# Attention query-key product from four split f32r products, an earlier chain start, a moved x3 bank turn and a third sig buffer

**Profile.** How to read it: one execution, slowest core, us unless ns; L and a number is a source line. 1 busy time by engine, 2 the same in 40 slices (tenths; PEclk the granted TensorE clock), 3 DMA queues, 4 the chain that set the end, 5 groups by cost and what they waited for, 6 DMA issues and landing times.

```text
span 1703.4 us, 30675 instructions
## 1 busy us (share of the span) xinstructions
PE 1670.7 (98%) x7957; PEld 1369.3 (80%) x7957; DVE 1292.6 (76%) x2997; ACT 829.1 (49%) x1477; POOL 989.5 (58%) x1126
## 2 busy tenths in 40 slices
PE   5999999999999999999999999999999999999998
PEld 4888888888878888888878788888878788888886
DVE  8888888888757777777777777777777777777765
ACT  2111111111136566666666666666656666665654
POOL 5666666665415555565555556566555556556555
PEclk9999999999999999999999999999999999999999
DMA  3001001100024555555564655565555555565463
GB/s 98 28 29 29 29 29 29 29 20 10 16 49 113 130 126 114 135 133 120 119 138 114 135 128 119 116 148 114 128 122 129 119 138 123 119 131 132 113 137 81
DMA packets 170270, 164.70 MB, mean 97 GB/s; under 512 B 77604, under 2 KB 106012, under 8 KB 170240
## 3 DMA queue, kind: packets, MB, share of 16 engines
q1 hardware_dynamic: 170240, 164.35, 42.2%
HBM read 149.82 MB, written 14.45 MB: 96 GB/s over the span
## 4 chain that ended last, share of the span: by engine, by line
PE 92%; DVE 3%; issue 2%; POOL 1%; ACT 1%; DMA 1%; POOLq 0%; SPq 0%; DVEq 0%; ACTq 0%
PE x_ps L1199 7%; PE x_ps L1193 7%; PE x_ps L1203 7%; PE x_ps L1207 7%; PE x_ps L1200 7%; PE x_ps L1194 7%; PE u_ps L1046 7%; PE u_ps L1048 7%; PE u_ps L1047 7%; PE y_ps L1235 6%; PE y_ps L1232 6%; PE y_ps L1233 6%; PE u_ps L1068 3%; PE ta_ps L1055 2%; PE pa L1132 2%
## 5 line engine op out<-in xcount | busy, mean ns | idle before, releaser
L537 POOL TENSOR_TENSOR scaled<-sig,cbb 128x512 f32<-128x512 f32 (+1 forms) x512 | 648.5, 1274 | 490.2 <-ACT sig L678 441.5
L983 DVE TENSOR_TENSOR x_ps<-x_ps,scaled 128x512 f32<-128x512 f32 (+1 forms) x512 | 350.8, 688 | 269.2 <-POOL scaled L537 266.3
L684 ACT ACTIVATE hid_hi<-x_ps 128x512 fp32r<-128x512 f32 (+1 forms) x544 | 322.3, 592 | 244.5 <-DVE x_ps L983 240.8
L678 ACT ACTIVATE sig<-x_ps 128x512 f32<-128x512 f32 (+1 forms) x544 | 322.2, 592 | 191.5 <-PE x_ps L1203 152.5
L989 DVE TENSOR_TENSOR hid_lo<-x_ps,hid_hi 128x512 fp32r<-128x512 f32 (+1 forms) x544 | 365.0, 671 | 27.1 <-ACT hid_hi L684 25.4
L1193 PE MATMUL x_ps<-x_hi,w_hi 128*128 128x512 f32 (+1 forms) x544 | 226.2, 416 | 0.6 <-ACT sig L678 0.5
L583 ACT ACTIVATE at_hi<-ta_ps 128x512 fp32r<-128x512 f32 x63 | 37.7, 598 | 375.9 <-PE t_ps L1057 375.9
L1199 PE MATMUL x_ps<-x_hi,w_hi 128*128 128x512 f32 (+1 forms) x544 | 213.6, 393 | 3.9 <-DVE hid_lo L989 3.8
L1235 PE MATMUL y_ps<-hid_lo,w_hi 128*128 128x512 f32 (+1 forms) x544 | 210.5, 387 | 0.3 <-DVE hid_lo L989 0.3
L1203 PE MATMUL x_ps<-x_lo,w_hi 128*128 128x512 f32 (+1 forms) x544 | 210.6, 387 | 0.0
L1194 PE MATMUL x_ps<-x_hi,w_lo 128*128 128x512 f32 (+1 forms) x544 | 210.4, 387 | 0.0
(11 more groups left out here) (148 smaller groups left out, 2415.9 us busy)
## 6 DMA issues: line engine op xcount, KB each, us to landing
cbb<-routing_weights SPq DMA_DIRECT2D x240, 512.0 KB, 6.1
chunk<-ffw SPq DMA_DIRECT2D x16, 408.0 KB, 3.2
cbb<-routing_weights SPq DMA_DIRECT2D x14, 384.0 KB, 5.0
h_tokens<-h_sb SPq DMA_DIRECT2D x63, 64.0 KB, 1.5
h_attended<-h SPq DMA_DIRECT2D x32, 126.0 KB
h2c<-h_attended SPq DMA_DIRECT2D x60, 64.0 KB, 2.3
out<-y_sb SPq DMA_DIRECT2D x60, 64.0 KB, 3.6
h_tok<-h_tokens SPq DMA_DIRECT2D x30, 126.0 KB
```

The source lines that it names most:

```text
L537: nc.gpsimd.tensor_tensor(scaled[:, q % 2, 0:w], sig[:, q % 2, 0:w], cbb[:, k % 2, (q - 2) % BATCH, 0:w], ALU.mult).then_inc(s_sc, 1)
L684: nc.scalar.activation(hid_hi[:, k, 0:width(g)], x3_ps[:, X3_SLOT[q], 0:width(g)], ACT.Copy).then_inc(s_hi, 1)
L983: nc.vector.tensor_tensor(hid, hid, factor, ALU.mult).then_inc(s_h, 1)
```

**Timings so far.**

| what | value |
|---|---|
| median of 3 runs | 1705.86 us (1705.62 to 1705.94) |
| profiled execution | 1705.21 us, span 1703.4 us |
| TensorE busy | 1670.7 us, 98% of the span |
| VectorE, ScalarE, GpSimd busy | 1292.6, 829.1, 989.5 us |
| TensorE's share of the chain that ended last | 92% |
| granted TensorE clock | 0.998 of full speed |
| stretch 860.40 to 937.00 us, one group period: TensorE busy | 76.36 of 76.60 us |
| query-key product of one group in the chain of waits (two passes in f32) | 0.86 us |
| step from one f32r product of 512 columns to the next, undisturbed | 0.227 us |
| `y_sb` addition of `finish` on GpSimd | 1.30 us |
| `scaled` multiplication on GpSimd | 1.29 us |

**Task.**

```python
h = tok(x, tok_W, tok_b)                       # (128, 63, 128): signatures @ W.T + b
h = h + attn(layernorm(h), Wq, Wk, Wv)
h = h + ffn(layernorm(h), w_gate, w1, w2, w3, w_sg, w_su, w_sd)

def attn(x, Wq, Wk, Wv):
    q = einsum('bnd,hd->bnh', x, Wq)
    k = einsum('bnd,hd->bnh', x, Wk)
    v = einsum('bnd,od->bno', x, Wv)
    attn = softmax(einsum('bqh,bkh->bqk', q, k), axis=1)
    return einsum('bqk,bko->bqo', attn, v)

def ffn(x, ...):                               # 64 experts of 64 hidden, top 6, and a shared one of 256
    scores = x @ w_gate.T
    comb = softmax over the top 6 scores of each token, 0 elsewhere
    x1 = silu(einsum('td,eid->tei', x, w1))
    x3 = einsum('td,eid->tei', x, w3)
    y = einsum('tei,eid->ted', x1 * x3, w2)
    return einsum('ted,te->td', y, comb) + silu(x @ w_sg.T) * (x @ w_su.T) @ w_sd.T
```

**Patch.**

- The attention's product with `qk_sb`, one f32 matmul of 512 columns, becomes four f32r matmuls of a high and a low part of both operands. ScalarE makes `xnT_hi` and VectorE `xnT_lo` once per group (not for group 0), and `qk_hi`, `qk_lo` once.
- HEAD goes from 7 to 6, and the first steps of the chain (var1 to xnT) stand one pair sooner. `finish` moves from pair 6 to pair 5 with HEAD.
- The list of x3 banks is turned: from pair 6 on banks q % 4 of the index q-6 in place of (q+3) % 4. The pair waited for is now q-4 in pairs 0 to 2, q-3 in pairs 3 to 8, long past in pair 9, q-4 from there on.
- `sig` and `scaled` have three buffers in place of two.

```diff
-HEAD = 7
+HEAD = 6
...
-        sig = sb("sig", [P, 2, CW])
-        scaled = sb("scaled", [P, 2, CW])
+        sig = sb("sig", [P, SIG_SLOTS, CW])
+        scaled = sb("scaled", [P, SIG_SLOTS, CW])
...
             def scale(g, q):
...
-                after(pool, s_h, n - 1)
+                after(pool, s_h, last_use(SIG_SLOT, g, q))
...
                 if name == "xnT":
                     act.wait_ge(s_pe, g * 8 + 1)
                     nc.scalar.activation(xnT[:].rearrange("p a b -> p (a b)"), pa[:], ACT.Copy).then_inc(s_ac, 1)
+                    if not (isinstance(g, int) and g == 0):
+                        nc.scalar.activation(xnT_hi[:], pa[:], ACT.Copy).then_inc(s_nhi, 1)
...
             def silu(g, q):
...
-                if q in (2, 3):
-                    after(act, s_h, n - 1)
+                u = q - last_gap(SIG_SLOT, q)
+                if 0 <= u < 2:
+                    after(act, s_h, g * NQ + u + 1)
                 else:
-                    after(act, s_sc, g * (NQ - 2) + q - (1 if q < 2 else 3))
+                    after(act, s_sc, g * (NQ - 2) + (u - 1 if u > 0 else u + 1))
...
+                if name == "xnT_lo" and not first:
+                    dve.wait_ge(s_nhi, g)
+                    nc.vector.tensor_tensor(xnT_lo[:], pa[:], xnT_hi[:].bitcast(F32), ALU.subtract).then_inc(s_nlo, 1)
...
+                elif name == "pe_pT":
+                    pe.wait_ge(s_qk, 4)
+                    pe.wait_ge(s_nlo, g)
+                    nc.tensor.matmul(pa[:], qk_hi[:], xnT_hi[:], start=True, stop=False)
+                    nc.tensor.matmul(pa[:], qk_lo[:], xnT_hi[:], start=False, stop=False)
+                    nc.tensor.matmul(pa[:], qk_lo[:], xnT_lo[:], start=False, stop=False)
+                    nc.tensor.matmul(pa[:], qk_hi[:], xnT_lo[:], start=False, stop=True).then_inc(s_pe, 1)
...
-X3_SLOT = [0, 1, 2, 0, 1, 2] + [(q + 3) % X3_SLOTS for q in range(NQ - 6)]
-
+X3_SLOT = [0, 1, 2, 0, 1, 2] + [q % X3_SLOTS for q in range(NQ - 6)]
+
+SIG_SLOTS = 3
+SIG_SLOT = [0, 1, 0, 1] + [q % SIG_SLOTS for q in range(NQ - 4)]
...
-RUN = {"tail": 8, "append": 30, "var1": 7, "rstd1": 8, "xn1": 9, "pe_xnT": 11, "xnT": 11, "pe_pT": 12, "pT": 12,
+RUN = {"tail": 8, "append": 30, "var1": 6, "rstd1": 7, "xn1": 8, "pe_xnT": 10, "xnT": 10, "xnT_lo": 10, "pe_pT": 12, "pT": 12,
```

More of the change, by code:

```diff
@@ L164, in audio_tower @@
         x_lo = sb("x_lo", [P, CW], F32R)
+        xnT_hi = sb("xnT_hi", [P, PT * P], F32R)
+        xnT_lo = sb("xnT_lo", [P, PT * P], F32R)
         cbb = sb("cbb", [P, 2, BATCH, CW])
-        sig = sb("sig", [P, 2, CW])
-        scaled = sb("scaled", [P, 2, CW])
+        sig = sb("sig", [P, SIG_SLOTS, CW])
+        scaled = sb("scaled", [P, SIG_SLOTS, CW])
         xn = sb("xn", [P, PT, D])
@@ L200, in audio_tower @@
         hid_lo = sb("hid_lo", [P, HID_SLOTS, CW], F32R)
+        qk_hi = sb("qk_hi", [P, D], F32R)
+        qk_lo = sb("qk_lo", [P, D], F32R)
         rep = sb("rep", [P, 2, BATCH, P])
@@ L264, in audio_tower @@
         s_tail = sem("s_tail")
+        s_nhi = sem("s_nhi")
+        s_nlo = sem("s_nlo")
         s_xr = sem("s_xr")
@@ L278, in after, with last_gap @@
                 eng.wait_ge(s, value)
-        def last_use(slots, g, q):
+        def last_gap(slots, q):
             d = 1
@@ L284, in last_use @@
                 d += 1
-            return g * NQ + q - d + 1
+            return d
+        def last_use(slots, g, q):
+            return g * NQ + q - last_gap(slots, q) + 1
         def wait_apart(eng, s, value, place):
@@ L534, in scale @@
                     pool.wait_ge(s_cbb[k % 2], 32 * (g * (NBATCH // 2) + k // 2 + k % 2))
-                after(pool, s_h, n - 1)
+                after(pool, s_h, last_use(SIG_SLOT, g, q))
                 w = width(g)
-                nc.gpsimd.tensor_tensor(scaled[:, q % 2, 0:w], sig[:, q % 2, 0:w], cbb[:, k % 2, (q - 2) % BATCH, 0:w],
+                j = SIG_SLOT[q]
+                nc.gpsimd.tensor_tensor(scaled[:, j, 0:w], sig[:, j, 0:w], cbb[:, k % 2, (q - 2) % BATCH, 0:w],
                                         ALU.mult).then_inc(s_sc, 1)
@@ L672, in silu @@
                 act.wait_ge(s_x1, n + 1)
-                if q in (2, 3):
-                    after(act, s_h, n - 1)
-                else:
-                    after(act, s_sc, g * (NQ - 2) + q - (1 if q < 2 else 3))
-                nc.scalar.activation(sig[:, q % 2, 0:width(g)], x1_ps[:, q % 2, 0:width(g)], ACT.Silu).then_inc(s_silu, 1)
+                u = q - last_gap(SIG_SLOT, q)
+                if 0 <= u < 2:
+                    after(act, s_h, g * NQ + u + 1)
+                else:
+                    after(act, s_sc, g * (NQ - 2) + (u - 1 if u > 0 else u + 1))
+                nc.scalar.activation(sig[:, SIG_SLOT[q], 0:width(g)], x1_ps[:, q % 2, 0:width(g)], ACT.Silu).then_inc(s_silu, 1)
             def high_part(g, q):
@@ L719, in _ @@
             act_step(0, "combT")
+            nc.scalar.activation(qk_hi[:], qk_sb[:], ACT.Copy).then_inc(s_qk, 1)
             pairs(0, range(EARLY, HEAD), prev=False)
@@ L961, in dve_step @@
                                             ALU.mult).then_inc(s_dv, 1)
-            NAMES = ("var1", "xn1", "sub", "v", "h2", "var2", "xn2", "top", "gsub", "taken", "comb")
+            NAMES = ("var1", "xn1", "xnT_lo", "sub", "v", "h2", "var2", "xn2", "top", "gsub", "taken", "comb")
             def x_low(g):
@@ L977, in hidden @@
                     dve.wait_ge(s_silu, n + 1)
-                    factor = sig[:, q % 2, 0:width(g)]
+                    factor = sig[:, SIG_SLOT[q], 0:width(g)]
                 else:
                     dve.wait_ge(s_sc, g * (NQ - 2) + q - 1)
-                    factor = scaled[:, q % 2, 0:width(g)]
+                    factor = scaled[:, SIG_SLOT[q], 0:width(g)]
                 hid = x3_ps[:, X3_SLOT[q], 0:width(g)]
@@ L1029, in _ @@
             replicate(3)
+            dve.wait_ge(s_qk, 3)
+            nc.vector.tensor_tensor(qk_lo[:], qk_sb[:], qk_hi[:].bitcast(F32), ALU.subtract).then_inc(s_qk, 1)
             pairs(0, range(EARLY + 1, HEAD), prev=False)
@@ L1150, in pe_step @@
                     transpose_group(xn, pa, g, DV["xn1"]).then_inc(s_pe, 1)
-                if name == "pe_pT":
-                    pe.wait_ge(s_ac, g * 8 + AC["xnT"])
+                if name == "pe_pT" and isinstance(g, int) and g == 0:
+                    pe.wait_ge(s_ac, AC["xnT"])
                     nc.tensor.matmul(pa[:], qk_sb[:], xnT[:].rearrange("p a b -> p (a b)"), start=True,
                                      stop=True).then_inc(s_pe, 1)
+                elif name == "pe_pT":
[5 more added lines that the diff above has]
+                    nc.tensor.matmul(pa[:], qk_hi[:], xnT_lo[:], start=False, stop=True).then_inc(s_pe, 1)
                 if name == "pe_score":
```

**Predicted.** The prediction took TensorE to bound the kernel from about 480 us on, busy for 76.36 us of a 76.60 us group period. Its terms were 1705.9 - 8 + 1 + 18 = about 1716 us, range 1706 to 1722.

**After the run.** The kernel needs nearly the same time, 0.33% more.

| | before | after |
|---|---|---|
| median of 7 runs each | 1705.62 us (1703.88 to 1706.98) | 1710.74 us (1710.36 to 1712.42) |
| ratio | | 1.0033, 95% interval 1.0022 to 1.0045 |
| span of the profiled execution | 1703.4 us | 1709.9 us |

The kernel became 0.33% slower. The interval of the ratio stands for 3.8 to 7.7 us.

A forecast was written before the change was run, and what follows sets the result against it.

The forecast's parts named there:

- TensorE's products bound the kernel: From about 480 us on, TensorE was taken as the bound, busy for 76.36 us of a 76.60 us group period.
- the turn's waits: At x3_hi of pairs 0 and 1, 0.54 us lost per turn; the turned banks give back about 8 us over 15 turns.
- The new wait at pair 8: x3_hi(8) waits for low_part(5), held back by var1: about 1.2 us in each of 15 groups, 18 us.
- The move of `finish` on GpSimd: finish, one pair ahead, delays scaled(6) on GpSimd by about 0.35 us.
- The four f32r products: In the attention's query-key product on TensorE: 0.91 us for 0.86 before, about 1 us more over all groups.
- the third sig buffer: The third buffer was to shorten no TensorE wait that could be found; no gain was counted.

**Why the time rose, and how far the prediction had it.**

**The main cause.** In the changed kernel TensorE waits once in each group, at the x3 product of pair 8, for VectorE's low part of pair 5. The wait is 1.19 us, and with the slow start behind it the step of pair 8 (from its first x1 matmul to that of the next pair) grows by 1.30 us, from 2.04 to 3.34. Three moves meet there. The turned list of x3 banks makes pair 8 reuse the bank of pair 5, three pairs back, where it was four. The earlier start of the chain puts the layer norm's statistics (var1, 1.20 us on VectorE) right ahead of that low part. And `finish`, moved from pair 6 to pair 5 with HEAD, delays the scaling of pair 6 on GpSimd, and so the product on VectorE ahead of var1. With the low part taken ahead of var1 and nothing else altered in the changed kernel, the step of pair 8 fell by 1.15 us and the kernel took 1700.64 us, for 1710.74. With `finish` alone moved back it fell by 0.31 us (1707.18 us). With the old banks and all the rest of the change it fell by all of 1.30 us (1704.78 us).

**What the change gained, and where it went.** The turned banks free the group's turn (pairs 0 and 1, where TensorE waited twice before the change), 0.815 us in each of 15 turns, 12.2 us. The banks alone, on the kernel before, took 1691.97 us, 13.5 us less than that kernel in the same comparison (1705.49 us); the trace shows 11.3 us of it in the loop over the groups. The change as a whole has this gain too, its turn is as short, and gives back more than it at pair 8.

**The steps of the prediction.**

- That TensorE's products bound the kernel was right. The period of a group is 75.94 us and not 76.60, which was a stretch a little longer than one; TensorE is busy for 75.70 us of it.
- That the turn's waits would go was right; the size was wrong. I counted the two gaps, 0.40 and 0.14 us, and forecast 8 us; the turn gave 15 x 0.815 = 12.2 us. What I left out is what follows a gap: before the change the step after each of the two late matmuls took 0.33 and 0.34 us where 0.227 is undisturbed, 0.21 us more in each turn, and some 0.06 us more were in the steps behind.
- The new wait at pair 8, 1.2 us from the rows of before, was measured as 1.19 us. Its price was forecast as 18 us; the steps of pair 8 sum to 14 x 1.298 + 1.25 in the first group + 0.22 in the last = 19.6 us. The difference is the slow step after the wait, and the last group, where `finish` makes a wait without var1.
- The move of `finish` on GpSimd was given 0.35 us of the wait in each group; moved back alone it freed 0.31 us.
- The four f32r products were to cost 1 us in all. They cost nothing: in the changed kernel pairs 12 and 13 take 5.692 us with them, and 5.699 us with the f32 product put back (1712.26 us for 1710.74). The Trainium skill, page "FP8 and Floating Point Precision", section "TensorE Precision Notes", says that a true FP32 product is four passes through the array, high and low parts crossed. These runs agree: one f32 product and four f32r ones fill the same time.
- That the third sig buffer shortens no wait of TensorE was right: with two the steps are the same within 0.006 us, and the kernel took 1712.13 us.
- Not foreseen: pairs 10 to 13 got 0.07 us shorter in each group, since the transposes no longer wait for `xn` (4.1 us in all before); with the f32 product put back they stayed 0.07 us shorter, so it is not the product. The delay at pair 8 gives `xn` its time: once that delay was taken away by putting the low part ahead of var1, the transposes waited 8.0 us.

**The sum.** The forecast's terms, 8 us less, 1 and 18 us more, add up to 11 us more, 1716.9 us; I put them down as about 1716 us. Measured was 5.1 us more. The rise was forecast with its cause, and twice too large. The turn gave 12.2 us and not 8, the products cost nothing in place of 1 us, and pairs 10 to 13 gave another 1.0 us; the steps at pair 8 cost 1.6 us more than forecast, which hid a part of these misses. From the first x1 matmul of the first group to that of the last pair the traces show 1198.27 us before and 1205.44 after, 7.2 us more: -12.2 at the turns, +19.6 at pair 8, -1.0 in pairs 10 to 13 of groups 1 to 14, and +0.8 in the first group outside pair 8, which I didn't follow further. The 2 us between 7.2 and 5.1 are not explained by a mechanism; both numbers lie within the interval (3.8 to 7.7 us), and the point where the loop starts differs from execution to execution, 491.2 to 495.5 us in the eight traces.

**What to carry to other kernels.**

When a rotation of buffers is shifted, the tight spot is moved and not removed: list for each index how many steps back its buffer was last used, and look at what else stands in the in-order queue of the engine that frees it, at each tight index. Here distance three was free in the plain pairs (in pair 7 the low part ended at 1034.24 us and the x3 product that needs its bank began at 1034.75, 0.5 us to spare), and it cost 1.3 us at pair 8, with 1.2 us of side work put in front of the release and `finish` delaying the product that this side work stands behind. A change that carries a good part and a bad part shows only their sum; run the parts alone before it is judged, as here the banks alone took 13.5 us off, and the whole change added 5.1.

**What the runs showed of the hardware.**

- A wait of TensorE costs more than its gap. Wherever an x3 product starts late in these traces, the matmul behind it starts 0.33 to 0.35 us later, not 0.227, though nothing is waited for. Two gaps of 0.54 us together cost 0.815 us. What goes with the slow start is the late weight load, and not the late matmul: with the low part put ahead of var1, the x3 product of pair 8 starts 0.24 us behind the matmul ahead of it, almost undisturbed, but its weight load had waited, and the next start is 0.34 us behind; it is so in 13 of 15 groups. In both cases the late load starts together with its own matmul and the next load 0.11 us behind it, where undisturbed it starts together with the matmul. The changed kernel, and then the one with the low part first:

```profile
1037.98 0.19 PEld L1226 LDWEIGHTS x_ps<-x_hi,w_hi 128*128 128x128 f32 x1 [1.45 <-DVE hid_lo L1007]
1038.09 0.19 PEld L1227 LDWEIGHTS x_ps<-x_hi,w_lo 128*128 128x128 f32 x1
```

```profile
1031.58 0.19 PEld L1226 LDWEIGHTS x_ps<-x_hi,w_hi 128*128 128x128 f32 x1 [0.27 <-DVE hid_lo L1007]
1031.69 0.19 PEld L1227 LDWEIGHTS x_ps<-x_hi,w_lo 128*128 128x128 f32 x1
```

```profile
1031.34 0.39 PE L1230 MATMUL x_ps<-x_lo,w_hi 128*128 128x512 f32 x1
1031.58 0.51 PE L1226 MATMUL x_ps<-x_hi,w_hi 128*128 128x512 f32 x1
1031.92 0.40 PE L1227 MATMUL x_ps<-x_hi,w_lo 128*128 128x512 f32 x1
```

  The Trainium skill, page "TensorE: Matmul & The Clock Gate", section "Back-to-back issue gap", says that the spacing of matmuls in a real kernel is set by the weight loads and the matmuls together. These traces agree: the weight load took 0.19 us and the undisturbed step 0.227 us, at a granted clock of 1.00, and a late load alone made a step of 0.34 us. Why the load behind a late one starts 0.11 us later is not shown.
- A f32 matmul of 512 columns holds TensorE for as long as four f32r matmuls of the same size, and its cost lies in two places. With the f32 product put back, the next matmul starts 0.45 us after it, and the one behind that another 0.64 us later, where 0.227 is undisturbed; together that is 0.86 us more than one undisturbed step. Four f32r matmuls take 4 x 0.227 = 0.91 us. Counted by pairs, the first half falls into pair 12 and the second into pair 13.
